# A transformer step on one core: queries, gate and up as high and low products, bias loaded head by head

### What is the reference?

```python
x = x + lora_ffn(moe(x, cond))          # 8 experts, top 2, and 2 shared; then a 256x256 linear layer + LoRA
x = x + fp4_ffn(attention(x, mask))     # x: (8, 512, 256)

# attention (16 heads of 64, one key and value head, causal, one null key in front)
q = (xn @ Wq); kv = xn @ Wkv            # xn = ln(x) * g_norm
q, k = l2norm(q) * q_scale, l2norm(k) * k_scale
sim = einsum(q, k) * 8 + rel_pos_bias   # the bias depends on i - j and on the head alone
sim = where(causal, -max, sim); sim = where(mask, sim, -max)
out = ln(softmax(sim) @ v @ Wout)
# fp4 FFN (256 -> 704 -> 256): input, hidden and weights quantised in blocks of 16
h = silu(xq @ Wgate.T) * (xq @ Wup.T); y = fp4(h) @ Wdown.T
```

### What does the change do?

Four things. Queries: `Wq` and the normalised, scaled input are split into a part rounded to fp32r and a rest, and each query unit is high*high + high*low + low*high, six matmuls in fp32r in place of two in fp32; ScalarE rounds, VectorE subtracts. Gate and up: the same for the quantised weights and inputs. Bias: the resident Toeplitz tile is replaced by four slots; each head step has its own load from DRAM, of the width that it needs, and GpSimd adds the mask to the slot before VectorE reads it; the mask product on TensorE, one of four products in each score pair, is gone. Setup: its loads, transposes and products are in another order, the products of the experts' down weights with the joined matrix are made there and not among the first batch's steps, bias rows are spread over 128 partitions before they are written, and the last three of nine operations of each FFN weight's quantisation are GpSimd's. Durations, dependencies and `WANTED` in the scheduler are new, so that the order of all steps differs.

```diff
@@ queries (TensorE)
-                for c in range(DC):
-                    mm = pe.matmul(w[:, :], xnT[:, c, t * P:(t + 1) * P], wq_w[:, c, half * 512:(half + 1) * 512],
-                                   start=(c == 0), stop=(c == DC - 1))
+                if i < 2:
+                    pe.wait_ge(xn_split, done(q * DC, DC - 1))
+                columns = slice(half * 512, (half + 1) * 512)
+                products = [(a, b, c) for a, b in ((xnT, wq_w), (xnT, wq_low), (xn_low, wq_w)) for c in range(DC)]
+                for n, (a, b, c) in enumerate(products):
+                    mm = pe.matmul(w[:, :], a[:, c, t * P:(t + 1) * P].bitcast(F32R), b[:, c, columns].bitcast(F32R),
+                                   start=(n == 0), stop=(n == len(products) - 1))
@@ gate_up (TensorE)
-                fw = fu_w if i % 2 else fg_w
-                for c in range(DC):
-                    mm = pe.matmul(w[:, 0:HH], xqT[:, c, :], fw[:, c, at:at + HH], start=(c == 0), stop=(c == DC - 1))
+                high, low = (fu_w, fu_low) if i % 2 else (fg_w, fg_low)
+                products = [(a, b, c) for a, b in ((xqT, high), (xqT, low), (xq_low, high)) for c in range(DC)]
+                for n, (a, b, c) in enumerate(products):
+                    mm = pe.matmul(w[:, 0:HH], a[:, c, :].bitcast(F32R), b[:, c, at:at + HH].bitcast(F32R),
+                                   start=(n == 0), stop=(n == len(products) - 1))
@@ score (TensorE)
-                    pe.wait_ge(mask_ready, done(q, 0))
...
-                products = [(mask_one[:, :], mask_row), (q_high[buf][:, j, :].bitcast(F32R), k_high[:, :].bitcast(F32R)),
+                products = [(q_high[buf][:, j, :].bitcast(F32R), k_high[:, :].bitcast(F32R)),
                             (q_high[buf][:, j, :].bitcast(F32R), k_low[:, :].bitcast(F32R)),
@@ low parts (VectorE)
+            def xn_low_part(sec, q, c):
+                dve.wait_ge(xn_rounded, done(q * DC, c))
+                dve.tensor_tensor(xn_low[:, c, :].bitcast(F32R), xn_whole[:, c, :], xnT[:, c, :], ALU.subtract)\
+                   .then_inc(xn_split, 1)
+
+            def xq_low_part(sec, q, t):
+                w = filled(sec, "XQ", t)
+                dve.wait_ge(xq_rounded, done(q * TT, t))
+                dve.tensor_tensor(xq_low[:, :, :].bitcast(F32R), w[:, 0:DC * P].rearrange("p (c t) -> p c t", c=DC),
+                                  xqT[:, :, :], ALU.subtract).then_inc(ring_freed[sec.bank("XQ", t)], 1)
@@ biased_scores (VectorE)
-                if n == 0:
-                    dve.wait_ge(ld_toeplitz, 16 * H)
                 apart()
+                dve.wait_ge(bias_ready, done(q * SLOTS, n))
                 dve.tensor_tensor_reduce(prob[:, n % 3, 0:width], scores[n % 2][:, 0:width],
-                                         toeplitz[:, h, SEQ - width:SEQ], -1.0, null_s[:, t % 2, 1, h:h + 1],
+                                         bias[:, n % BIAS_SLOTS, 0:width], -1.0, null_s[:, t % 2, 1, h:h + 1],
                                          ALU.add, ALU.min, minus_max[:, n:n + 1]).then_inc(s_freed, 1)
@@ bias slots (SyncE queue, then GpSimd)
+            def load_bias(sec, q, n):
+                t, h = n // H, n % H
+                width = (t + 1) * P
...
+                if q > 0 or n >= BIAS_SLOTS:
+                    sp.wait_ge(s_freed, done1(q * SLOTS, n - BIAS_SLOTS))
+
+                src = bass.AP(tensor=bias_rows.tensor, offset=h * P * (SEQ + P) + P - 1 + SEQ - width,
+                              ap=[[SEQ + P - 1, P], [1, width]])
+                sp.dma_start(bias[:, n % BIAS_SLOTS, 0:width], src).then_inc(bias_loaded[n % BIAS_SLOTS], 16)
...
+            def mask_bias(sec, q, n):
+                width = (n // H + 1) * P
+                slot = bias[:, n % BIAS_SLOTS, 0:width]
...
+                pool.wait_ge(bias_loaded[n % BIAS_SLOTS], 16 * done(q * (SLOTS // BIAS_SLOTS), n // BIAS_SLOTS))
+                pool.tensor_tensor(slot, slot, mask_add[:, 0:width], ALU.add).then_inc(bias_ready, 1)
@@ setup: the down products, now here (TensorE)
+                    pe.wait_ge(ffn0_ready, 1)
+                    down_transposes(1)
+                    down_products(0)
+                    for g in range(2, NX // WGRP):
+                        down_transposes(g)
+                        down_products(g - 1)
+                    down_products(NX // WGRP - 1)
@@ setup: the bias rows (SyncE queue), after the loads
-                    sp.dma_start(bias_rows[:, :, :], rows[:, :].unsqueeze(1).broadcast_to([H, P, SEQ + P]))\
-                      .then_inc(rows_stored, 16)
...
+            for r in range(COPIES):
+                sp.dma_start(bias_rows[:, r * H:(r + 1) * H, :],
+                             rows[r * H:(r + 1) * H, :].unsqueeze(1).broadcast_to([H, H, SEQ + P])).then_inc(rows_stored, 16)
@@ the scheduler's durations, us by engine (T TensorE, A ScalarE, V VectorE, G GpSimd, D a load or store)
-        "Q": "T1.72", ... "GU": "T1.19",
-        "S": f"T{(.5, .56, .78, 1.02)[min(2 * i // H, TT - 1)]}",
+        "Q": "T1.42", ... "GU": "T.98",
+        "S": f"T{(.4, .43, .58, .77)[min(2 * i // H, TT - 1)]}",
+        "BL": f"D.35 G{.12 + .29 * w}",
```

More of the change, by code:

```diff
@@ new lines @@
+        "KTr": (-46652,),
+        "KV": (-275476, -711708,),
+        "KVr": (-122285, -423486,),
+        "KX": (-289922,),
+        "LN": (144943,),
+        "LNX": (243660,),
+        "LX": (-247148,),
+        "MK": (363949,),
+        "NT": (435327, -88353,),
+        "NTr": (504998, -71228,),
+        "Q": (67882, -567945,),
+        "QT": (-756756, 416407,),
+        "QTr": (-260459, 91873,),
+        "Qc": (-640296, 49731,),
+        "Qe": (141942,),
+        "Qr": (937312,),
+        "Qs": (-61756,),
@@ new lines @@
+        "XB": (-823623,),
+        "XL": (50633, -199212,),
+        "XT": (-66984, -289757,),
+        "XTr": (-271041, -447377,),
+    },
+    {
[11 rows of a table added]
+        "DNr": (-399231, -111222, -141404,),
[11 rows of a table added]
+        "HTr": (-311967, -52043, -70113, 106685, -106659, -308771,),
+        "KEEP": (-155046, -32425, -109227, 138945,),
+        "KN": (11158,),
+        "KT": (-191644,),
+        "KTr": (-20816,),
+        "KV": (-31691, -404845,),
+        "KVr": (-89576, 79245,),
+        "KX": (8684,),
+        "LN": (-43154,),
+        "LN2": (-624054, -39524, -307189,),
+        "LNX": (-82190,),
[11 rows of a table added]
+        "NTr": (-227553, -125883,),
+        "OE": (-232782, -48014, -8115, -43098, -136572, -46181, -282014, -59580, -169741, -486391, -49320, -306388,
+               140129, -390570, 228463,),
+        "PV": (-393005, -399691, -241169, -66193, -147057, -386963, -66595, -45271, -98217, -448128, -58048, -325287,
+               -541198, -79621, -399969,),
+        "Q": (-154025, -493261, -444344, -106962, 33193, -10235, 56446, -355463,),
+        "QT": (-148199, -419983, -338072, -362899, 48125, -69939, -80846, 113465,),
+        "QTr": (197565, -404577, -113408, -271323, -221684, -42144, -228965, -97264,),
+        "Qc": (85072, -283116, -47162, 1348, -280461, -210780, -41552, -16799,),
+        "Qe": (-66019, -402095, -288520, 11704,),
+        "Qr": (-205798, -403108, -24250, 52642,),
+        "Qs": (-305636, -174780, 16539, -14446,),
+        "RB": (-379609, -388839, -127735, 4504, -307824, -45565, -50540, -300558, -273336, -141293, -3178, -122692,
+               107845, -287012, -170823,),
+        "RT": (24325,),
+        "RTr": (-85729,),
[21 rows of a table added]
+        "WNr": (-318244, 84239, 69352,),
+        "WO": (-357514, -403203, 72756,),
+        "WOr": (-49629, -52622, -125027,),
[12 rows of a table added]
+        "XQr": (-108665, -288246, -614409,),
+        "XT": (-576263, -202990,),
+        "XTr": (-42257, -153680,),
+    },
@@ L634, in plans @@
     once = [("WF", i) for i in range(3 * F4H)] + [(kind, i) for kind in ("WT", "WTr") for i in range(11)]
-    once += [(kind, i) for kind in ("WD", "WDr", "WM", "WMr") for i in range(-(-NX // WGRP))]
     return [schedule([s for s in steps if offset(*s) in offsets] + (once if offsets == (1,) else []), wanted)
@@ L802, in adaln_ffn_kernel @@
         null_b = sb("null_b", [P, H])
-        toeplitz = sb("toeplitz", [P, H, SEQ])
-        mask_one = sb("mask_one", [P, P], BF16)
+        bias = sb("bias", [P, BIAS_SLOTS, SEQ])
+        mask_add = sb("mask_add", [P, SEQ], BF16)
         wout_w = sb("wout_w", [P, HP, D])
@@ L837, in adaln_ffn_kernel @@
         n_gate, n_up, n_down = of_late(HK, D), of_late(HK, D), of_late(DC, HID)
+        n_wq = late[:, taken[0]:taken[0] + DC * H * DH].rearrange("p (c n) -> p c n", c=DC)
         q_buf = of_late(HK * D)
@@ L921, in _ @@
                           .then_inc(stage_loaded[n], 16)
+                    for n in range(2):
+                        expert_inputs(n)
+                    sp.dma_start(n_w2[:, :, :], w2.rearrange("(c p) n -> p c n", p=P)).then_inc(ld_w2, 16)
```

(186 more changed lines are left out.)

462 lines of the change are left out of this document (179 added, 283 removed), and 400 rows, old and new, of tables (WANTED, w).

### Where does the old version spend its time?

How to read it: one execution, slowest core, us unless ns; L and a number is a source line. 1 busy time by engine, 2 the same in 40 slices (tenths; PEclk the granted TensorE clock), 3 DMA queues, 4 the chain that set the end, 5 groups by cost and what they waited for, 6 DMA issues and landing times.

```text
span 1716.1 us, 29312 instructions
## 1 busy us (share of the span) xinstructions
PE 1598.7 (93%) x9328; PEld 1143.7 (67%) x9328; DVE 1301.8 (76%) x3768; ACT 867.4 (51%) x2428; POOL 178.7 (10%) x149
## 2 busy tenths in 40 slices
PE   3797999999999999999999999999999999999975
PEld 2574777677766776677766776677766776665653
DVE  4795677878777877877777877778777878777753
ACT  1314455546465545646456545645457454566640
POOL 2002010110002000110002000110011100010000
PEclk8797999999999999999999999999999999999987
DMA  7870000000000000000000000000000000000000
GB/s 193 124 146 13 1 4 5 2 15 4 4 4 16 1 4 6 3 17 4 4 4 16 1 5 4 5 17 4 4 4 16 1 4 5 4 4 4 4 4 6
DMA packets 24410, 29.53 MB, mean 17 GB/s; under 512 B 2814, under 2 KB 19238, under 8 KB 24262
## 3 DMA queue, kind: packets, MB, share of 16 engines
q1 hardware_dynamic: 23056, 25.96, 6.9%
q0 software_dynamic: 576, 1.71, 0.4%
q10 hardware_dynamic: 630, 0.01, 0.0%
HBM read 18.23 MB, written 9.44 MB: 16 GB/s over the span
## 4 chain that ended last, share of the span: by engine, by line
PE 83%; DVE 5%; issue 4%; ACT 3%; POOL 0%; DVEq 0%; POOLq 0%; ACTq 0%
PE ring L1544 13%; PE ring L1697 9%; PE scores L1641 9%; PE attn_out L1663 9%; PE probs_t L1651 8%; PE ring L1557 8%; PE ring L1610 6%; PE ring L1680 6%; PE ring L1713 5%; PE attn_out L1668 3%; PE ring L1619 2%; PE ring L1705 1%; ACT sb_late L1439 1%; PE ring L1595 1%; DVE sb_late L1936 1%
## 5 line engine op out<-in xcount | busy, mean ns | idle before, releaser
L1936 DVE CUSTOM_DVE_ANT_0 sb_late<-scores,sb_toeplitz,sb_null_s 128x512 f32<-128x512 f32 (+3 forms) x512 | 269.8, 547 | 98.6 <-PE scores L1641 53.7
L1439 ACT ACTIVATE sb_late<-probs_t 128x256 f32<-128x256 f32 (+3 forms) x479 | 209.4, 437 | 254.4 <-PE probs_t L1651 235.4
L1435 ACT ACTIVATE sb_late<-sb_late,sb_minus_max 128x512 f32<-128x512 f32 (+3 forms) x512 | 284.2, 557 | 89.0 <-DVE sb_minus_max L1936 85.1
L1651 PE MATMUL probs_t<-sb_ident,sb_late 128*128 128x128 f32 x1280 | 235.6, 283 | 28.5 <-ACT sb_late L1439 27.2
L1651 PEld LDWEIGHTS probs_t<-sb_ident,sb_late 128*128 128x128 f32 x1280 | 155.0, 142 | 108.4 <-issue 76.3
L1663 PE MATMUL attn_out<-sb_late,sb_values 128*64 128x256 f32 x1280 | 169.9, 395 | 3.9 <-ACT sb_late L1439 3.9
L1557 PE MATMUL ring<-sb_down_w,sb_hidT 128*128 128x256 f32 x640 | 155.4, 382 | 0.0
L1339 POOL TENSOR_TENSOR sb_qss<-sb_qss,sb_minus_half 128x16 f32<-128x16 f32 x32 | 93.3, 2914 | 494.6 <-DVE sb_qss L1904 494.6
L1557 PEld LDWEIGHTS ring<-sb_down_w,sb_hidT 128*128 128x128 f32 x640 | 115.5, 190 | 17.3 <-issue 2.1
L1610 PE MATMUL ring<-sb_wq_w,sb_xnT 128*128 128x512 f32 x256 | 123.8, 609 | 1.5 <-DVE sb_q_low L1922 1.5
L1663 PEld LDWEIGHTS attn_out<-sb_late,sb_values 128*64 128x64 f32 x1280 | 83.1, 138 | 58.8 <-issue 28.1
(11 more groups left out here) (240 smaller groups left out, 2957.4 us busy)
## 6 DMA issues: line engine op xcount, KB each, us to landing
bias_rows<-sb_xnT SPq DMA_DIRECT2D x1, 5120.0 KB, 54.0
sb_x_tok<-in_x_dram SPq DMA_DIRECT2D x8, 512.0 KB, 4.7
sb_toeplitz<-bias_rows SPq DMA_DIRECT2D x16, 256.0 KB, 5.1
out_dram<-sb_late SPq DMA_DIRECT2D x32, 128.0 KB, 1.7
sb_stage<-in_L_cond_w_gate_dram SPq DMA_DIRECT2D x2, 512.0 KB, 6.1
sb_wq_w<-in_L_cond_Wq_dram SPq DMA_DIRECT2D x1, 1024.0 KB
sb_wout_w<-in_L_cond_Wout_dram SPq DMA_DIRECT2D x8, 128.0 KB
sb_down_w<-in_L_cond_w_down_dram POOLq DMA_DIRECT2D x1, 1024.0 KB, 11.7
```

The source lines that it names most:

```text
L1435: act.activation(prob[:, n % 3, 0:width], prob[:, n % 3, 0:width], ACT.Exp, scale=-1.0, bias=minus_max[:, n:n + 1], accum_out=row_sum[:, n ...
L1439: copy_probs(act, q, n, lambda out, in_: act.activation(out, in_, ACT.Copy))
L1651: mm = pe.transpose(probs_t[:, j * P:(j + 1) * P], prob[:, n % 3, j * P:(j + 1) * P], ident[:, :])
L1936: dve.tensor_tensor_reduce(prob[:, n % 3, 0:width], scores[n % 2][:, 0:width], toeplitz[:, h, SEQ - width:SEQ], -1.0, null_s[:, t % 2, 1, ...
```

### How long did it take before?

| | before |
|---|---|
| median of 3 runs | 1718.25 us (1715.99 to 1718.34) |
| the profiled execution | 1718.08 us, span 1716.1 us |
| granted TensorE clock, mean | 0.966 |
| TensorE busy | 1598.7 us, 93% |
| VectorE busy | 1301.8 us, 76% |
| ScalarE busy | 867.4 us, 51% |
| GpSimd busy | 178.7 us, 10% |
| chain of waits that ended last | TensorE 83%, VectorE 5%, issue 4%, ScalarE 3% |
| bytes moved | HBM read 18.23 MB, written 9.44 MB |

### What did the forecast say?

TensorE was taken to set the time in the steady batches. Of 91 us off it, a sixth lost to new waits left 76 us; with 8 us at the start, 1718 - 76 - 8 = 1634 us, range 1602 to 1668.

### Faster or slower?

| | before | after |
|---|---|---|
| median of 4 runs each | 1717.51 us | 1773.38 us |
| lowest to highest | 1715.99 to 1718.34 us | 1772.35 to 1774.26 us |
| span of the profiled execution | 1716.1 us | 1770.5 us |
| TensorE busy; VectorE; GpSimd | 1598.7; 1301.8; 178.7 us | 1574.1; 1426.0; 646.5 us |

What follows compares the result with a forecast made beforehand.

Steps and rivals of the forecast that it cites:

- the mask adds on GpSimd: Steady batches: GpSimd adds the mask to every bias slot, about 0.4 to 1.7 us each, 66 us a batch.
- VectorE's share of busy time: Steady batches: VectorE gets some 2.5 us of low parts per batch and would be busy about 84% of it.
- The wait for a bias slot: Heads close together: slot reload of about 7 us against 11.6 us for four slots; a sixth of the saving lost.
- the forecast's rival: Wide heads: load, GpSimd and VectorE bind, over 0.2 us in each of 512 heads beyond the saving, 1750 us; slower 0.06.
- The 91 us off TensorE: Steady batches: query units 20 us, gate and up units 29 us, dropped mask product about 42 us, together 91 us.
- The two terms for matrix units: Query units 1.72 to 1.40 us, 64 times, 20 us; gate and up units 1.19 to 0.96 us, 128 times, 29 us.
- The score term: Score pairs: dropping the mask product, one of four equal products, saves 0.08 to 0.27 us over 256 pairs, about 42 us.
- columns off TensorE as coming off the end almost one for one: Steady batches: TensorE sets the time, busy 195.94 of 200 us, so its saved columns shorten the kernel almost fully.
- The setup: Start: down products leave the first batch for the setup, a third of FFN quantisation leaves VectorE; 8 us saved.

### Why was the prediction wrong?

The forecast was 1634 us, from 1602 to 1668; measured were 1773.38 us, against 1717.51 us before.

**The main cause.** The forecast took the mask adds on GpSimd as free but for some new waits on the bias slots, since GpSimd had little to do. This step failed. The kernel after gives GpSimd 512 adds of 128 to 512 columns on SBUF, 445.8 us in all. While one runs, VectorE's operations that have two inputs in SBUF, and its scalar operations from SBUF to SBUF, are held until it is about done: the mean of one on four elements went from 162 to 269 ns, of one with two inputs and 704 columns from 884 to 1146 ns, and a scalar one of 256 columns from 291 to 521 ns. With the adds narrowed to one column and all else of the change left, the kernel took 1701.88 us, 71.5 us less, VectorE's busy time fell from 1426.0 to 1329.4 us, and the operation on four elements was back at 163 ns. With nothing but such adds put into the kernel before, it took 1771.02 us against 1716.63 us. Both ways the adds account for the measured loss of 56 us, and in the kernel after they hide 15 us of gain besides. The forecast priced the adds on GpSimd's own account, 66 us a batch on an engine with room, and looked for the cost only in the wait for a slot.

The Trainium skill, page "SBUF — State Buffer", section "Who interferes with whom", states this hold: a VectorE instruction with two SBUF inputs, or in a two-port mode, and a GpSimd instruction that reads SBUF exclude each other, and the second one blocks fully. The trace agrees: an operation of 0.28 us that began 0.33 us into a GpSimd add of 1.31 us took 1.14 us and ended 0.16 us after it, while the maximum step, with one input in PSUM, kept its 745 ns. The section lets the pair be held by any GpSimd instruction that reads SBUF, for its whole length; in this the runs differ, and the measurement decides. GpSimd's busy time is not what counts: a power on 1 to 6 elements, up to 1363 ns long by the profile (whose spans on GpSimd are rough), in each add's place left another operation on four elements at the 154 ns that it has with one-column adds (248 ns with the wide ones), and the kernel at 1702.7 us.

**How 97 us on VectorE became 71 us at the end, on an engine that was 76% busy.** The forecast took VectorE's share of busy time as room. But VectorE is a link in the chain of every head: maximum on VectorE, exponential on ScalarE, transposes on TensorE. ScalarE's waits for the maximum went from 85.1 to 187.0 us in all, TensorE's for the copy that frees a bank of transposed probabilities from 27.2 to 42.0 us. With the narrow add they were 136.0 and 28.6 us: half of ScalarE's rise and nearly all of TensorE's come with the wide adds, the rest with the change's other parts. By the waits of the kernel before, then of the kernel after:

```profile
ACT sb_late L1435 <- DVE sb_minus_max L1936: 85.1, 134, 5.3
...
PE probs_t L1651 <- ACT sb_late L1439: 27.2, 45, 1.5
```

```profile
ACT sb_late L1587 <- DVE sb_minus_max L2085: 187.0, 254, 2.7
...
PE probs_t L1779 <- ACT sb_late L1591: 42.0, 58, 1.9
```

The loss lies in the steady batches. The key and value products of the first and the last batch stand 1542.5 - 129.1 us apart in the kernel after, 201.9 us a batch; before they stood 1488.5 - 133.8 us apart, 193.5 us a batch. Seven times 8.4 us is 59 us; the first such product came 4.7 us earlier. Before, then after:

```profile
L1595 PEld LDWEIGHTS ring<-sb_kv_w,sb_xnT x128: 186/190/337, 133.8 to 1488.5; 128*128 128x128 f32 x128
```

```profile
L1720 PEld LDWEIGHTS ring<-sb_kv_w,sb_hidT x128: 186/190/337, 129.1 to 1542.5; 128*128 128x128 f32 x128
```

**The wait for a bias slot.** The forecast took a load of 5.1 us and 1.7 us of GpSimd for each slot, and a sixth of the saving lost to it. The loads took 1.8 to 2.7 us, the widest add 1.27 us, and with neither loads nor adds the kernel took 1699.06 us, against 1701.88 us with loads and narrow adds. This term is zero within the measurement. Nor did the forecast's rival come about, 1750 us because load, add and maximum bind as a chain: in the kernel after VectorE's maximum step waited for the mask add 4.5 us in all, and the power in the add's place, which is as long a link, gave 1702.7 us. That 1750 us lies near the measured time is chance.

```profile
sb_bias<-bias_rows SPq DMA_DIRECT2D x128, 256.0 KB, 2.7
...
sb_bias<-bias_rows SPq DMA_DIRECT2D x128, 64.0 KB, 1.8
```

**The 91 us off TensorE.** The two terms for matrix units held: a query unit went from 1.72 to 1.40 us and a gate or up unit from 1.19 to 0.97 us, 20 and 28 us in all. The score term was mis-sized: the mask product was taken as a quarter of the pair by columns, 42 us. The pairs lost 0.02 to 0.12 us each, 15 us, and the kernel before with the mask product left out took 1702.89 us against 1715.56 us, 12.7 us. That makes 63 us of columns, not 91. TensorE's busy time as a whole fell by less, from 1598.7 to 1549.3 us with the narrow add; no run shows where the other 14 us are.

From the chain of waits of the kernel with the narrow add, a gate and an up unit, a score pair and a query unit:

```profile
960.95 1.40 PE ring L1739 x6
...
994.59 1.93 PE ring L1826 x12
...
1002.97 0.71 PE scores L1769 x6
```

**Where the 63 us went without the hold.** The forecast took columns off TensorE as coming off the end almost one for one. In the old order of the steps that nearly held: without the mask product, 15 us of columns, the kernel before was 12.7 us faster. In the new kernel it failed: with the adds narrowed only 15 us came out at the end, and of the 19.3 us between the two profiled spans (1716.1 and 1696.8 us) 4.8 lie before the first key and value product, 4.0 in the seven batches that follow and 10.5 behind the last such product. From 400 to 1400 us TensorE was busy 979.18 us before and 956.33 us with the narrow add, and a batch took 193.5 and 193.0 us (the last of these from 1479.7 - 129.0 us): TensorE's work fell by 4.9 us a batch, and nearly all of it became idle time, 4.0 us a batch before and 8.4 us now. It is not VectorE's new low parts: without them the kernel took 1700.0 us. It is not the bias loads. What is left is the new order of the steps and the longer chains that the split queries and inputs have (round on ScalarE, subtract on VectorE, then multiply); the chain of waits shows VectorE's steps between TensorE's there, but no run told these two apart, and the cause stays open.

```profile
1023.28 0.72 PE scores L1769 x6
1024.00 0.49 PE probs_t L1779 x3
...
1024.66 0.62 DVE sb_late L2085
...
1025.28 0.47 DVE sb_late L2132
...
1026.12 0.68 DVE sb_q_low L2072
...
1027.66 0.44 DVE sb_late L777
...
1028.23 0.62 DVE sb_late L2085
...
1029.76 0.56 DVE sb_late L2090
...
1030.46 1.52 PE attn_out L1791 x12
```

In these 7 us the chain lies on VectorE, which takes LayerNorm (L2132), a query's low part (L2072) and quantisation (L777) between two heads' maxima (L2085). TensorE is not idle all this time: it has queries, transposes and scores to do beside the chain, and was busy 4.80 of the 5.97 us, VectorE 5.44, in this window of the same run:

```profile
1024.49:1030.46 5.97, 4.80 (x28) 3.54 (x27) 5.44 (x16) 4.74 (x10) 1.10 (x4) 1.00 0.20 52
```

**The setup.** 8 us were forecast; the first key and value product came 4.7 us earlier. The direction was right, the size was about half.

### What carries over to other kernels?

Work given to an idle GpSimd is not free when it streams through SBUF: before moving it there, list VectorE's operations with two SBUF inputs or plain SBUF-to-SBUF scalar form, and charge them the time in which the two overlap; a VectorE group whose mean grows while its shape stays the same is the sign. A product among others in one unit is priced by the length of the whole unit with and without it, not by its columns. And before counting a saving on the engine that sets the time, look at what stands second in its chain: here, with the adds narrowed, TensorE was busy 49 us less in all and idle 30 us more (147.5 us against 117.4).

### What did the runs show that I had not expected?

- GpSimd's narrow powers hold nothing that shows: 512 of them, 624 to 1363 ns long each by the profile (whose spans on that engine are rough), left VectorE's busy time at 1330.7 us, against 1329.4 us with one-column adds. The adds, 1270 ns at 512 columns, made it 1426.0 us.
- 512 loads more in the kernel, 84 MB beside a TensorE at 96% of its time, changed nothing that could be measured.
- For two heads side by side, a bf16 product of 128 columns each, in front of three fp32r products of the same width, added 0.02 us to a pair of 0.48 us, and one of 512 columns 0.12 us to 0.90 us.
